# Attention pipeline: the fp16 split of the expert weights put on other steps, and the loop over steps 8 to 15 written out

## What was changed

Conversions now follow tables. ScalarE has up to two places in a step, one early (HIGH1) and the old one at the end (HIGH2); VectorE has the old place (LOW1) and one at the end of the step (LOW2). Steps 9, 10, 13, 14 and 17 convert nothing on VectorE; steps 4, 5, 6, 12 and 16 convert two units. Units 15, 16 and 17 keep their places on VectorE. The loop of steps 8 to 15 is replaced by straight code on every engine that had it.

```diff
--- before.py
+++ after.py
@@ -319,6 +319,11 @@
         FIRST = 8
 
         STEPS = B + 6
+
+        LOW1 = {3: 0, 4: 1, 5: 3, 6: 5, 7: 7, 8: 8, 11: 9, 12: 10, 15: 12, 16: 13}
+        LOW2 = {4: 2, 5: 4, 6: 6, 12: 11, 16: 14, B + 2: 15}
+        HIGH1 = {s: LOW2[s] for s in LOW2 if s < B + 2}
+        HIGH2 = {s - 1: LOW1[s] for s in LOW1} | {B + 1: 15, B + 2: NU - 2, B + 3: NU - 1}
         B1 = 8
         EARLY = B - Q
 
@@ -330,10 +335,7 @@
             for s in range(FIRST):
                 step(s, s % 4)
                 between("A", s)
-            with eng.Fori(FIRST, B - 3, 4) as i:
-                for v in range(4):
-                    step(i + v, v)
-            for s in range(B, steps):
+            for s in range(FIRST, steps):
                 step(s, s % 4)
 
         def shared_half(of, half):
@@ -572,6 +574,8 @@
                 tile(s, v, 2, exps)
                 if not isinstance(s, int) or s < B + 4:
                     group(s, v, 9, route_exp)
+                if s in HIGH1:
+                    weights_high(HIGH1[s], HIGH1[s])
                 tile(s, v, 5, copy_xT)
                 if isinstance(s, int) and s == B + 4:
                     route_exp(B - Q)
@@ -581,7 +585,8 @@
                 tile(s, v, 3, relu)
                 tile(s, v, 4, high)
                 tile(s, v, 0, normalise)
-                tile(s, v, 2, weights_high, count=NU)
+                if s in HIGH2:
+                    weights_high(HIGH2[s], HIGH2[s])
 
             def gate(G, n, j, m):
                 act.wait_ge(G["up_mm"], n + 1)
@@ -1004,7 +1009,7 @@
 
             def latent_all(b, u):
                 dve.wait_ge(S["st_mm"], b + 1)
-                if u == 3 and (not isinstance(b, int) or b == B - 1):
+                if u == 3 and b >= 7:
                     dve.wait_ge(S["pre_mm"], b - 3)
                 V.tensor_copy(gmv[:, u % 2, :], TS[:, 2 * L:2 * L + 2]).then_inc(S["gmv_done"], 1)
 
@@ -1274,8 +1279,8 @@
                     full_counts()
                 tile(s, v, 3, latent_out)
                 group(s, v, 9, group_compare)
-                if not ending:
-                    tile(s, v, 3, weights_low, count=NU)
+                if s in LOW1:
+                    weights_low(LOW1[s], LOW1[s])
                 group(s, v, 10, token_weights)
                 group(s, v, 9, group_equal)
                 group(s, v, 10, destinations)
@@ -1301,8 +1306,8 @@
                 tile(s, v, 3, relu_low)
                 group(s, v, 9, top_four)
                 group(s, v, 9, top_replace)
-                if ending:
-                    tile(s, v, 3, weights_low, count=NU - 2)
+                if s in LOW2:
+                    weights_low(LOW2[s], LOW2[s])
 
             def hidden(G, n, j, m):
                 dve.wait_ge(G["silu_ready"], n + 1)
```

## The program it belongs to

```python
x = x + xattn(layernorm(x), ctx)        # 16 batches of 128 x 256
x = x + moe(layernorm(x))               # 2,048 tokens, width 256

def xattn(input1, input2):              # latent 64, dims 128
    theta_x = einsum('ld,bdt->btl', theta_w, input2) + theta_b
    phi_x = einsum('ld,bdt->blt', phi_w, input1) + phi_b[:, None]
    p = softmax(einsum('btl,bls->bts', theta_x, phi_x))
    g_x = einsum('ld,bdt->btl', g_w, input1) + g_b
    t_x = einsum('bts,bsl->blt', p, g_x)
    h = relu((t_x - mean) * rsqrt(var + 1e-5) * ln_gamma + ln_beta)   # over the whole latent
    return einsum('ol,blt->bot', out_w, h) + out_b[None, :, None] + input2

def moe(xt):                            # 16 experts of width 176 in 4 groups, 2 groups, 4 experts
    scores = softmax(xt @ Wg.T)
    combine = scores of the 4 best experts inside the 2 best groups, else 0
    h = silu(xt @ W1[e].T) * (xt @ W3[e].T)
    y = sum over e of combine[:, e] * (h @ W2[e].T)
    z = silu(xt @ Ws1.T) * (xt @ Ws3.T) @ Ws2.T     # the shared expert, width 352
    return y + z
```

## Where the time went without the edit

| what | value |
|---|---|
| time, median of 3 runs (lowest to highest) | 371.5 us (368.58 to 375.05) |
| profiled execution: its time, its span | 371.41 us, 369.6 us |
| PE busy in the span | 317.4 us (86%) |
| VectorE busy | 252.2 us (68%) |
| ScalarE busy | 191.5 us (52%) |
| VectorE's weight conversions (L1077), 18 | 24.4 us |
| wst DMA, 608 KB, issue to landing | 3.9 us |

### Profiler output for the unedited kernel

How to read it: one execution, slowest core, us unless ns; L and a number is a source line. 1 busy time by engine, 2 the same in 40 slices (tenths; PEclk the granted TensorE clock), 3 DMA queues, 4 the chain that set the end, 5 groups by cost and what they waited for, 6 DMA issues and landing times.

```text
span 369.6 us, 9442 instructions
## 1 busy us (share of the span) xinstructions
PE 317.4 (86%) x2654; PEld 244.0 (66%) x2655; DVE 252.2 (68%) x946; ACT 191.5 (52%) x473; POOL 187.7 (51%) x223
## 2 busy tenths in 40 slices
PE   0597999997999989985677789999999997799886
PEld 0266768775778867874566356777777774477675
DVE  2566667798876998798667368666666663456693
ACT  0476746563665556651231165776767674466600
POOL 0554313111264566653875777577656654545550
PEclk9988569996998899996868599999999999999999
DMA  8913220211243324442432999998989856879996
GB/s 273 366 69 85 104 80 15 77 60 61 77 139 115 131 54 132 130 135 109 129 148 98 199 281 204 177 267 193 174 155 138 165 126 120 157 166 356 349 272 227
DMA packets 82596, 58.36 MB, mean 158 GB/s; under 512 B 59002, under 2 KB 76029, under 8 KB 82560
## 3 DMA queue, kind: packets, MB, share of 16 engines
q1 hardware_dynamic: 62976, 38.81, 40.3%
q0 software_dynamic: 6912, 17.84, 16.1%
q10 hardware_dynamic: 12672, 1.27, 3.8%
HBM read 24.97 MB, written 24.53 MB: 134 GB/s over the span
## 4 chain that ended last, share of the span: by engine, by line
PE 28%; SPq 8%; issue 7%; DVE 6%; POOL 6%; DMA 3%; ACT 1%; ACTq 0%; DVEq 0%
PE banks L814 11%; PE bank L832 8%; SPq L445 5%; POOL slot_rows L1539 5%; PE bank L814 3%; DMA ctx_all<-slot_rows 2%; SPq L459 2%; PE bank L920 2%; PE banks L920 1%; DVE x_all L1484 1%; DMA slot_rows<-rows_all,slot_k 1%; SPq L375 1%; PE bank L820 1%; DVE hid L1309 1%; POOL rs L1526 1%
## 5 line engine op out<-in xcount | busy, mean ns | idle before, releaser
L1592 POOL DMA_INDIRECT ranked<-wst,ctx_all x80 | 80.2, 1003 | 53.5 <-issue 25.7
L1539 POOL DMA_INDIRECT slot_rows<-rows_all,slot_k x64 | 66.6, 1041 | 21.3 <-issue 17.4
L814 PE MATMUL banks<-w,ctx_all 128*128 x324 | 59.3, 322 | 5.6 <-DMA ctx_all<-slot_rows 3.4
L832 PE MATMUL bank<-w,hT 128*128 (+1 forms) x400 | 56.7, 273 | 0.2 <-ACT wst L623 0.2
L814 PEld LDWEIGHTS banks<-w,ctx_all 128*128 128x128 f16 x324 | 31.8, 100 | 22.3 <-DMA ctx_all<-slot_rows 5.3
L759 PE MATMUL banks<-xT_all,w 128*118 128x128 f16 (+1 forms) x576 | 44.8, 251 | 0.0
L759 PEld LDWEIGHTS banks<-xT_all,w 128*118 128x118 f16 x576 | 43.4, 163 | 0.4 <-DVE ctx_all L1233 0.4
L623 ACT ACTIVATE wst<-bank,ctx_all 128x256 f32<-128x256 f32 x80 | 37.8, 473 | 11.3 <-PE bank L832 5.6
L1313 DVE TENSOR_TENSOR hh<-hid,hh 128x48 f16<-128x48 f32 x80 | 16.7, 209 | 32.1 <-ACT hh L593 31.2
L832 PEld LDWEIGHTS bank<-w,hT 128*128 128x128 f16 (+1 forms) x400 | 35.7, 98 | 3.2 <-DVE hT L1449 0.4
L593 ACT ACTIVATE hh<-hid 128x176 f16<-128x176 f32 x80 | 28.0, 350 | 17.4 <-DVE hid L1309 15.7
(11 more groups left out here) (183 smaller groups left out, 682.2 us busy)
## 6 DMA issues: line engine op xcount, KB each, us to landing
wst<-w_dram SPq DMA_DIRECT2D x18, 608.0 KB, 3.9
w<-ranked SPq DMA_DIRECT2D x16, 512.0 KB, 8.2
x_all<-x_dram SPq DMA_DIRECT2D x4, 512.0 KB, 8.1
ctx_all<-ctx_dram SPq DMA_DIRECT2D x1, 1536.0 KB, 11.2
slot_rows<-pad_rows SPq DMA_DIRECT2D x9, 144.0 KB
ctx_all<-slot_rows ACTq DMA_DIRECT2D x80, 1.0 KB
ranked<-wst,ctx_all POOLq DMA_INDIRECT x80
ctx_all<-slot_rows SPq DMA_TRANSPOSE x72
```

The source lines that it names most:

```text
L814: i = mm(U[j][:, 0:UP1], xt(2 * part + k), up_at(wcol, k, wpart), start=k == 0 and (wpart, part) == (0, 0), stop=k == 1 and wpart == 1)
L832: i = mm(y[:, 0:T], hT[0:rows, j, k * P:(k + 1) * P], down_at(wcol, rows, col), start=start and n == 0, stop=stop and n == len(DOWN) - 1)
L1539: G.indirect_dma_start(scatter_rows, bass.IndirectOffsetOnAxis(ap=slot_k[:, b * TOPK + k:b * TOPK + k + 1], axis=0), rows32[:, b * ROW32:( ...
L1592: G.indirect_dma_start(ranked, bass.IndirectOffsetOnAxis(ap=pair(m)[1], axis=0), y_sb[:, m % YB, :], None, bounds_check=(TOPK + 1) * TOKEN ...
```

## On the chip

New time over old: 1.0198, so slower.

The changed kernel is slower: a median of 380.66 us (376.42 to 385.09, 10 runs) against 374.14 us (368.58 to 377.06, 10 runs), a ratio of 1.0198 with a 95% interval of 1.0131 to 1.0266, so slower, by about 2%. Medians here are over all runs of a kernel, and ratios only over its runs within 1.5% of the fastest, which is why the two can differ.

What follows compares the result with a forecast made beforehand. The prediction took the first part's steps as held by PE, or by VectorE where a group is routed. It summed 3.9 + 0.6 - 1.2 = 3.3 us less, giving 368 us, with a range of 363.5 to 372.5.

Steps and rivals of the forecast that it cites:

- the routing steps would give back 4.5 us: Steps without VectorE's conversion: 1.3 us less each in 9, 13 and 17, 0.3 us each in 10 and 14.
- five second conversions would cost 1.2 us: At VectorE's end in five steps, ahead of the next step's moments: 0.2 to 0.3 us each, 1.2 us together.
- 1.26 us of idle ahead of the relu in step 12: VectorE's idle in step 12, cited as slack for the second conversions, though not behind the new place.
- The prediction's own way to the other side: PE bounds nearly all steps, routing steps give nothing back, five second conversions delay the next moments 1.4 us each: 378 us.
- Unit order and buffers stay ahead of need: Loads of the units' weights: claimed to stay ahead of the conversions in the new order, with no cost counted.
- The loop written out: Straight code for the loop's steps: counted as nothing, since its steps show the same gaps as the written ones.

Runs made afterwards that it cites:

- both traces of the changed kernel: The changed kernel's first run, median 380.66 us, and its repeat with no edit, 380.44 us against 373.55 for the kernel before, ratio 1.0191.
- the early half of the change: Against the kernel before: loop written out, steps 4 and 5 convert two units, 9 and 10 none, later steps one each; 374.40 us against 374.85, ratio 0.9994.
- The late half of the tables: Against the kernel before: loop written out, steps 12, 15 and 16 convert two units, 13, 14 and 17 none; median 377.63 us, ratio 1.0012.

## Review

### Why the prediction was wrong

The prediction was 3.3 us faster, 368 us; the kernel became about 7 us slower, 380.7 us. It said that the routing steps would give back 4.5 us and that five second conversions would cost 1.2 us.

**The main cause, and the step that failed: the price of a second conversion at VectorE's end.** The prediction set 0.2 to 0.3 us for each, with 1.26 us of idle ahead of the relu in step 12 as slack. That idle lies ahead of the new place and can't pay for work behind it. It was also no property of the step: it belonged to a trace in which step 12 ran at a granted clock of 0.84, and where the step ran at 1.00 it is 0.20 us. What comes next on VectorE is the next step's moments of the latent, for which PE waits. With the second conversions of VectorE cut from 1,216 to 64 columns and all else as in the changed kernel, the time fell from 380.4 to 373.4 us on one chip (ratios to the kernel before 1.0191 and 0.9974), so the five cost 7.0 us, 1.4 each. The prediction's own way to the other side had that price right (the full 1.4 us each), and was given too little weight. Most of it lies late: from step 12 to step 17 the trace fell from 56.3 to 50.0 us, and PE's wait at the start of step 13 from 2.00 to 0.32 us. The price shows without any drop of the clock too. Step 12 with two conversions took 10.77 us in the changed kernel and 8.97 us with one, when the loop alone was written out, at a granted clock of 1.00 and with 8.64 us of PE's work in both.

**The cost went on through the clock.** From step 12 to step 17 VectorE's work fell by 2.9 us with the conversions cut short, and the stretch by 6.3 us. The granted clock was 0.84 over it, and 0.93 with the short conversions, with PE busy for 50.7 and 46.6 us over the same matmuls. That the longer waits of PE brought the lower clock is argued from this pair and not shown by a run of its own. In the first trace of the changed kernel the clock was still 1.00 in the first microsecond after the wait of 2.01 us, and 0.50 two microseconds after it; in the second it was 0.50 within the wait of 2.00 us already, and the pair of matmuls behind it took 1.11 us instead of 0.65. But step 12 had a drop in three of eight traces, the kernel before among them, and the longest wait of PE for the moments at its start was 0.6 us in all of them. The Trainium skill, "TensorE: Matmul & The Clock Gate", section "HAM oscillation — how this bites in real kernels", tells of a kernel whose waits for DMA between groups of matmuls threw PE's clock back to half rate each time. The waits here are for VectorE; the lower clock of the run with the longer waits agrees with that, and the drops in step 12 do not follow from it.

**"Unit order and buffers stay ahead of need" was wrong.** A load can start only when the low part of the unit two before it is converted, and takes 4.1 us to land. The prediction did not lay that time beside the steps. In steps 4 and 5 the doubled conversions ask for units 3 and 4 sooner than that: VectorE had freed the two buffers at 37.8 and 39.9 us, and ScalarE could begin on the new contents at 42.2 and 45.5 us, after waits of 2.6 and 1.2 us, the first with the exponentials behind it. Steps 5 and 6 took 22.8 us together in both traces of the changed kernel, 19.1 us when these two loads were cut to 128 columns, and 19.5 us when only the loop was written out. Over steps 4 to 9 the gain was 1.7 to 3.4 us, since step 7 ran at a lower clock than in one of the two traces. With the loads cut the kernel took 374.9 us, and the kernel before, run beside it, 374.9 too (ratio 1.0037 against 1.0198 for the changed kernel). The changed kernel was not run beside it on one chip, and so the rest of that gain of some 6 us stays open.

**The relief of the routing steps was about right in sum, and not in its parts.** Predicted were 1.3 us each for steps 9, 13 and 17 and 0.3 us each for 10 and 14, 4.5 us. In the changed kernel step 9 took 10.54 us against 11.42 with the loop alone written out, and step 10 took 10.82 against 11.76. In step 10 it is PE's busy time that fell, from 11.56 to 10.62 us over the same 102 matmuls, at a granted clock of 0.84 instead of 0.74: there the relief came by the clock. Steps 13 and 14 gave back 1.9 us only when the second conversions were short (10.59 and 10.73 us against 11.70 and 11.56); in two traces of the changed kernel they took 23.8 and 24.8 us together, at a lower clock and behind the second conversion. Step 17, from VectorE's scaling of the attended latent in one step to that in the next, took 11.50 us with the loop alone, 11.07 in the changed kernel and 10.21 with the second conversions short. The stretch from step 17 to the experts fell from 53.3 to 51.4 us, but it took 51.8 us as well in a kernel with only the early half of the change, in which step 17 still converts; so most of that is not the relief of step 17.

**The loop written out was rightly counted as nothing.** Alone it took 372.7 us against 374.9, ratio 0.997 (0.9929 to 1.0011).

So the balance, by single traces and only roughly: with VectorE's second conversions short the routing steps gave back some 5.1 us (1.9 in steps 9 and 10, 1.9 in 13 and 14, 1.3 in 17), and still that kernel only came out even with the kernel before. Of the 5 us of cost that are left, 2.4 lie in steps 4 to 9 (47.9 us against 45.5 with the loop alone), where ScalarE still waited 4.1 us for loads, and no run assigns the rest. The 7.0 us of VectorE's second conversions come on top and are the loss. A kernel with the early half of the change alone came out even, 374.4 us, ratio 0.9994.

What stays open: the expert part, the same code in all runs, took 156.5 to 162.3 us in eight traces, and nothing here explains that; of the 10.4 us between the two first traces 4.5 lie in it, and the 7 us of the medians are the better measure. The late half of the tables alone had a median of 377.6 us, but with runs from 370.8 to 382.6, which by themselves decide nothing. The added work of ScalarE, which now has the same second conversions, was not tried by itself; where no load was awaited it was small, 9.15 us for step 16 with it and VectorE's short, against 9.01 without either.

### What to carry to other kernels

In a software pipeline the idle time of an engine pays only for work put ahead of it, at that point of its order: read what stands right behind the new place and who waits for it. Before idle time is counted as slack, read the granted clock of the stretch it stands in: here it was 1.2 us at 0.84 and 0.2 us at 1.00. Work moved from a step that one engine bounds to one that PE bounds is free only if PE's next input doesn't stand behind it. And when two units of a two-buffer stream are put into one step, lay the load's landing time beside the distance between freeing the buffer and asking for it again.

### What the runs showed of the hardware that was not expected

- The same early steps ran at two speeds. Four matmuls of the scores took 1.13 us at 22.5 us of the kernel before and 2.07 us at 22.8 us of the changed one, with the same work ahead of them. The stretch from the first row maximum to the second took 5.96 us in two traces and 7.60 us in six. The profile shows a granted clock of 1.00 for it in all of them, but its record of the clock begins at about 21 us in the two and only at 29 to 37 us in the six, so that 1.00 is not a reading there, and the doubled time of the matmuls speaks for the lower level.
- Removing 6.0 us of work from VectorE gave 7.0 us back. From step 12 to step 17 PE's granted clock was 0.93 instead of 0.84, and PE was busy 4.1 us less over the same matmuls.
- A load of 608 KB that landed in 4.1 us was too slow for a step of 8.2 us, since the step leaves it only the part between the freeing of the buffer (37.8 us) and the next demand for it (39.6 us).
